# Space gate's logits by strips, late warm-up groups dropped, and VectorE weighs five of eight expert outputs in 21 of 25 pairs of tiles

**Profile.** The page is one execution under the profiler, slowest core; times in us unless marked ns, Lnnn a source line. Parts: engine busy times, 40 slices in busy tenths (PEclk is TensorE's granted clock), DMA queues, the critical chain, the costliest instruction groups (busy, mean ns, idle before and its releaser), DMA issues. The chain is left out here.

```text
span 227.7 us, 4810 instructions; the slowest of 8 cores (226.8 to 227.7 us)
## 1 busy us (share of the span) xinstructions
PE 210.1 (92%) x1568; PEld 167.7 (74%) x1568; DVE 166.0 (73%) x570; ACT 168.1 (74%) x441; POOL 142.6 (63%) x128
## 2 busy tenths in 40 slices
PE   6199899989999999999999999999979999999992
PEld 6175656759887886969969789877847666888882
DVE  2867879883244293742989766998999997999892
ACT  2167999878457798875978892668997998756760
POOL 4505549984216035191333379858949999999996
PEclk9999999999999999999999999999999999999999
DMA  6999910000000000000000000101010111101121
GB/s 147 284 250 409 289 46 3 0 0 3 0 3 0 3 1 3 0 4 1 0 3 0 1 3 0 49 0 47 4 46 0 46 46 52 46 0 46 46 93 61
DMA packets 3864, 11.60 MB, mean 51 GB/s; under 512 B 432, under 2 KB 560, under 8 KB 3600
## 3 DMA queue, kind: packets, MB, share of 16 engines
q1 hardware_dynamic: 3840, 11.30, 15.4%
HBM read 8.08 MB, written 3.21 MB: 50 GB/s over the span
## 5 line engine op out<-in xcount | busy, mean ns | idle before, releaser
L698 ACT ACTIVATE part<-bank,gv 128x128 f32<-128x128 f32 x175 | 48.8, 388 | 11.4 <-POOL tok L518 4.5
L1265 DVE SCALAR_TENSOR_TENSOR part<-bank,gv,part 128x128 f32<-128x128 f32 x196 | 53.7, 341 | 2.3 <-ACT part L698 2.2
L960 PE MATMUL bank<-weh,xh 128*128 128x512 f32 x98 | 41.1, 420 | 2.9 <-DVE part L1265 2.3
L962 PE MATMUL bank<-weh,xl 128*128 128x512 f32 x98 | 38.7, 395 | 0.0
L961 PE MATMUL bank<-wel,xh 128*128 128x512 f32 x98 | 38.7, 395 | 0.0
L512 POOL TENSOR_TENSOR part<-part 128x512 f32<-128x512 f32 (+1 forms) x25 | 31.9, 1275 | 4.1 <-DVE part L1265 4.1
L529 ACT ACTIVATE j<-bank,small 32x384 f32<-32x384 f32 (+5 forms) x48 | 30.9, 676 | 1.8 <-PE bank L770 1.2
L854 PE MATMUL bank<-x1h,wch 128*128 128x256 f32 (+1 forms) x120 | 29.8, 286 | 0.6 <-ACT j L529 0.6
L855 PE MATMUL bank<-x1h,wcl 128*128 128x256 f32 (+1 forms) x120 | 29.2, 281 | 0.0
L960 PEld LDWEIGHTS bank<-weh,xh 128*128 128x128 f32 x98 | 18.4, 188 | 10.6 <-issue 5.5
L488 POOL TENSOR_TENSOR x1l<-tok,x1h 128x768 fp32r<-128x768 f32 x8 | 16.1, 2028 | 14.2 <-ACT x1h L615 14.2
(11 more groups left out here) (158 smaller groups left out, 477.2 us busy)
## 6 DMA issues: line engine op xcount, KB each, us to landing
out<-tok SPq DMA_DIRECT2D x12, 256.0 KB, 2.0
x_in<-in_x SPq DMA_DIRECT2D x4, 448.0 KB, 12.8
wcl_f<-in_wide SPq DMA_DIRECT2D x1, 1764.0 KB, 19.8
x_in<-in_x SPq DMA_DIRECT2D x4, 384.0 KB, 11.0
wggs<-in_wggs SPq DMA_DIRECT2D x1, 1200.5 KB, 14.8
wel_f<-in_expert SPq DMA_DIRECT2D x1, 512.0 KB, 15.3
xl_f<-in_expert_b SPq DMA_DIRECT2D x1, 512.0 KB, 17.0
small<-in_small SPq DMA_DIRECT2D x1, 356.5 KB, 8.1
```

What stands on the lines that cost most here:

```text
L698: last = nc.scalar.activation(part[:, place, e, :], bank(f"low{i}", u)[:, e * C:(e + 1) * C], ACT.Copy, scale=gv[u % 2][:, cell(i), e:e + 1])
L960: nc.tensor.matmul(dst, xh[o][:, own], weh[:, half], start=True, stop=False)
L962: return nc.tensor.matmul(dst, xl[o][:, own], weh[:, half], start=False, stop=True)
L1265: return nc.vector.scalar_tensor_tensor(out=sums[:, place, :], in0=src, scalar=weight[:, e:e + 1], in1=onto, op0=ALU.mult, op1=ALU.add)
```

**Timings so far.**

| | us |
|---|---|
| median of 3 runs | 230.14 (229.85 to 246.43) |
| the profiled execution | 229.52 |
| its span, slowest core | 227.7 |
| TensorE (PE) busy | 210.1 |
| VectorE (DVE) busy | 166.0 |
| ScalarE (ACT) busy | 168.1 |
| GpSimd (POOL) busy | 142.6 |
| chain that ended last: POOL | 23% of the span |

**Task.**

```python
def _cbr(y, Wc, s, b):            # 1x1 convolution, scale and shift, relu
    return relu(einsum('oc,bchw->bohw', Wc, y) * s + b)

# x: (64, 128, 28, 28); S = 784 pixels, IC = 32, IS = 196
def _L0_conv_ref(x, ...):
    theta, phi = _cbr(x, th_w, ...), _cbr(x, ph_w, ...)
    Gs = einsum('bci,bcj->bij', theta, phi)
    Gs_joint = _cbr(concatenate([transpose(Gs), Gs], 1), ggs_w, ...)
    g_xs = mean(_cbr(x, gxs_w, ...), axis=1)
    ys = concatenate([g_xs, Gs_joint], 1)
    W_ys = einsum('oc,bchw->bohw', ws2_w, _cbr(ys, ws1_w, ...)) * ws2_s + ws2_b
    x = sigmoid(W_ys) * x         # space gate: one logit for each pixel
    ...                           # the same once more over channels (thc, phc, ggc, gxc, wc1, wc2)
    return sigmoid(W_yc) * x

def _L0_ffn_ref(x, router_w, router_b, expert_w, expert_b):   # 8 experts of 128x128, top 2
    top_p, top_i = top_k(softmax(x @ router_w + router_b), 2)
    top_p = top_p / sum(top_p)
    expert_out = einsum('bnd,edc->bnec', x, expert_w) + expert_b
    return einsum('bnk,bnkc->bnc', top_p, take_along_axis(expert_out, top_i))

x = x + _L0_conv_ref(_ln_c(x), ...)
t = to_tokens(x)
t = t + _L0_ffn_ref(_ln_t(t), ...)
```

**Change tried.** Each unit's space logits were 14 TensorE issues with the hidden layer as stationary operand and one or two moving columns. Now the second-layer weights, padded to 32 columns, are stationary, and the hidden layer moves 256 columns at a time into four strips of 32 partitions. VectorE clamps the 128x256 strips into SBUF, a new step (`zt`) turns them back by two transposes, and ScalarE's exp reads the needed columns. The three groups of warm-up matmuls at the end of TensorE's list are gone. ScalarE weighs three outputs instead of four, and VectorE five, in ten more pairs of tiles (21 instead of 11); such a pair needs two GpSimd additions, not three. The orders of all engines and the bank list are written anew; of them the diff below shows only parts, among them the loads.

```diff
 DS, DC = (1 + IS) // 4, (1 + IC) // 4
-WARM_UP = 0
 FILL = 4
-FILLS = 6
+FILLS = 3
 E = 8
 HALF = E // 2
 
-BY_ACT = ("343443", "444444", "334434", "3443333")
+BY_ACT = ("333343", "343434", "333333", "3333333")
...
-SEXP, SONE = slice(16, 16 + TILES), slice(32, 32 + TILES)
+SEXP, SONE = slice(0, GRID), slice(GRID, 2 * GRID)
...
-                  ("wc1_s", 1), ("wc1_b", 1), ("wc2_f", 1), ("ws2", PAIR), ("ws2_rest", 1), ("pref", E),
+                  ("wc1_s", 1), ("wc1_b", 1), ("wc2_f", 1), ("ws2", 32), ("ws2_rest", 32), ("pref", E),
...
 SP_ORDER = """
-load.0/0 load.1/0 load.0/1 small_in/0 load.1/1 wggs_in/0 load.0/2 load.1/2 expert_in/0 wide_in/0 load.1/3 load.0/3
+load.0/0 load.1/0 load.0/1 load.1/1 small_in/0 wggs_in/0 load.0/2 load.1/2 load.0/3 wide_in/0 load.1/3 expert_in/0
 store.0/0 store.1/0 store.2/0 store.0/1 store.1/1 store.2/1 store.0/2 store.1/2 store.2/2 store.0/3 store.1/3
 store.2/3 store.3/3
 """
...
-fill.0/0 fill.1/0 y.0.0/0 fill.2/0 y.1.0/0 y.0.1/0 y.1.1/0 tp.0/0 tp.1/0 tt.0/0 tt.1/0 gx/0 mix/0 y.0.0/1 y.1.0/1
...
-low.10/3 high.10/3 low.11/3 high.11/3 low.12/3 high.12/3 fill.3/0 fill.4/0 fill.5/0
...
+fill.0/0 fill.1/0 fill.2/0 y.0.0/0 y.1.0/0 y.0.1/0 y.1.1/0 tp.0/0 tp.1/0 tt.0/0 tt.1/0 gx/0 mix/0
+y.0.0/1 y.1.0/1 y.0.1/1 y.1.1/1 joint.0.0/0 joint.0.1/0 joint.1.0/0 joint.1.1/0 tp.0/1 tp.1/1 hid.0/0 y.0.0/2 tt.0/1
+tt.1/1 y.1.0/2 hid.1/0 gx/1 mix/1 zs/0 y.0.1/2 y.1.1/2 zt/0 joint.0.0/1 joint.0.1/1 joint.1.0/1 joint.1.1/1 centre/0
...
-        sz, gain = sb("sz", [T, TILES]), sb("gain", [T, TILES])
+        zt, gain = sb("zt", [T, 2 * T]), sb("gain", [T, GRID])
...
             def space_exp(u):
-                need(act, "szlogit_ready", u, 1)
-                nc.scalar.activation(bank("zs", u)[:, SEXP], sz[:, :], ACT.Exp).then_inc(sem("sexp_ready"), 1)
+                need(act, "zt_filled", u, 1)
+                turned = bank("zs", u)[:, 2 * T:4 * T].rearrange("p (t g s) -> p g t s", t=2, g=4)[:, :, :, 0:PAIR]
+                by_tile = bank("zs", u)[:, SEXP].rearrange("p (g t b) -> p g t b", g=4, t=2)
+                nc.scalar.activation(by_tile, turned, ACT.Exp).then_inc(sem("sexp_ready"), 1)
...
             def space_logit(u):
...
                 need(pe, "hid_ready", u, 2)
                 free(pe, "zs", u)
-                for j in range(NT):
-                    nc.tensor.matmul(bank("zs", u)[:, PAIR * j:PAIR * j + PAIR], hid[:, j * T:(j + 1) * T], part_of("ws2"),
-                                     start=True, stop=True)
-                last = nc.tensor.matmul(bank("zs", u)[:, LAST:TILES], hid_rest[:, :, :], part_of("ws2_rest"), start=True,
-                                        stop=True)
-                last.then_inc(sem("zs_filled"), 1)
+                for g in range(3):
+                    nc.tensor.matmul(bank("zs", u)[32 * g:32 * g + 32, 0:2 * T], part_of("ws2"),
+                                     hid[:, 2 * T * g:2 * T * g + 2 * T], start=True, stop=True)
+                twice = hid_rest.rearrange("k r c -> k (r c)").unsqueeze(1).to_broadcast([128, 2, T])
+                nc.tensor.matmul(bank("zs", u)[96:128, 0:2 * T], part_of("ws2_rest"), twice, start=True, stop=True)\
+                    .then_inc(sem("zs_filled"), 1)
+
+            def space_turn(u):
+
+                need(pe, "szlogit_ready", u, 1)
+                for t in range(2):
+                    last = nc.tensor.transpose(bank("zs", u)[:, 2 * T + T * t:3 * T + T * t], zt[:, T * t:T * t + T], ident)
+                last.then_inc(sem("zt_filled"), 1)
 
...
             def space_clamp(u):
 
                 need(dve, "zs_filled", u, 1)
-                need(dve, "sexp_ready", u - 1, 1)
-                nc.vector.tensor_scalar(sz[:, :], bank("zs", u)[:, 0:TILES], CLAMP, None, ALU.min)\
+                need(dve, "zt_filled", u - 1, 1)
+                nc.vector.tensor_scalar(zt[:, :], bank("zs", u)[:, 0:2 * T], CLAMP, None, ALU.min)\
                     .then_inc(sem("szlogit_ready"), 1)
 
```

More of the change, by code:

```diff
@@ L127 @@
-x_low.1/3 add.2/2 x_low.2/3 add.3/2 x_low.3/3 add.4/2 add.5/2 add.0/3 add.1/3 add.2/3 add.3/3 add.4/3 add.5/3 add.6/3
+x1_low.0/0 x1_low.1/0 rstd1.2/3 tp_low.0/2 tp_low.1/2 x1_low.0/1 x1_low.1/1 x2_add/0 rstd2.2/0 x_low.0/0 x1_low.0/2
+x1_low.1/2 x_low.1/0 tp_low.0/3 tp_low.1/3 x2_add/1 rstd2.2/1 x_low.2/0 add.0/0 x1_low.0/3 x1_low.1/3 x2_add/2
+x_low.3/0 rstd2.2/2 add.1/0 x_low.0/1 add.2/0 add.3/0 x_low.1/1 add.4/0 x_low.2/1 x_low.3/1 add.5/0 add.0/1 x2_add/3
+add.1/1 x_low.0/2 add.2/1 rstd2.2/3 add.3/1 x_low.1/2 add.4/1 x_low.2/2 add.5/1 add.0/2 add.1/2 x_low.3/2 x_low.0/3
@@ L128 @@
+x_low.1/3 add.2/2 x_low.2/3 add.3/2 add.4/2 add.5/2 add.0/3 add.1/3 x_low.3/3 add.2/3 add.3/3 add.4/3 add.5/3 add.6/3
 """
 ACT_ORDER = """
[L130 to L133, removed]
@@ new lines @@
+tp_high.1/0 gx_relu.0/0 gx_relu.1/0 y_copy.0.0/1 y_copy.1.0/1 y_copy.0.1/1 y_copy.1.1/1 joint_relu.0.0.0/0
+joint_relu.0.0.1/0 joint_relu.0.1.0/0 joint_relu.0.1.1/0 joint_relu.1.0.0/0 tp_relu.0/1 tp_relu.1/1 joint_relu.1.0.1/0
+joint_relu.1.1.0/0 joint_relu.1.1.1/0 norm1_high/2 tp_high.0/1 hid_relu.0/0 hid_relu.1/0 y_copy.0.0/2 tp_high.1/1
+gx_relu.0/1 gx_relu.1/1 space_exp/0 y_copy.1.0/2 y_copy.0.1/2 y_copy.1.1/2 joint_relu.0.0.0/1 joint_relu.0.0.1/1
+joint_relu.0.1.0/1 joint_relu.0.1.1/1 joint_relu.1.0.0/1 joint_relu.1.0.1/1 x1_high.0/0 joint_relu.1.1.0/1
@@ new lines @@
+joint_relu.1.1.1/1 tp_relu.0/2 x1_high.1/0 hid_relu.0/1 rest_high/0 hid_relu.1/1 tp_relu.1/2 tp_high.0/2 chan_relu.0/0
+chan_relu.1/0 gram_copy.0/0 gram_copy.1/0 tp_high.1/2 space_exp/1 jc_relu/0 chan_relu.2/0 x1_high.0/1 x1_high.1/1
+hc_relu/0 channel_exp/0 rest_high/1 y_copy.0.0/3 cg_rest/0 gx_relu.0/2 gx_relu.1/2 y_copy.1.0/3 norm1_high/3
+chan_relu.0/1 chan_relu.1/1 joint_relu.0.0.0/2 joint_relu.0.0.1/2 joint_relu.0.1.0/2 joint_relu.0.1.1/2
+joint_relu.1.0.0/2 joint_relu.1.0.1/2 joint_relu.1.1.0/2 joint_relu.1.1.1/2 y_copy.0.1/3 hid_relu.0/2 gram_copy.0/1
@@ new lines @@
+y_copy.1.1/3 norm2_high/0 tp_relu.0/3 hid_relu.1/2 y2_copy.0/0 tp_relu.1/3 gram_copy.1/1 y2_copy.1/0 y2_copy.2/0
+y2_copy.3/0 chan_relu.2/1 space_exp/2 jc_relu/1 logit_copy/0 x_high.0/0 gx_relu.0/3 x1_high.0/2 x1_high.1/2
+rest_high/2 hc_relu/1 x_high.1/0 gx_relu.1/3 router_exp/0 x_high.2/0 channel_exp/1 cg_rest/1 tp_high.0/3 tp_high.1/3
+chan_relu.0/2 gate_low.0/0 chan_relu.1/2 joint_relu.0.0.0/3 joint_relu.0.0.1/3 joint_relu.0.1.0/3 joint_relu.0.1.1/3
+gram_copy.0/2 joint_relu.1.0.0/3 joint_relu.1.0.1/3 joint_relu.1.1.0/3 norm2_high/1 joint_relu.1.1.1/3 gate_low.1/0
@@ new lines @@
+chan_relu.2/2 hid_relu.0/3 gram_copy.1/2 hid_relu.1/3 y2_copy.0/1 y2_copy.1/1 y2_copy.2/1 jc_relu/2 y2_copy.3/1
+space_exp/3 gate_low.2/0 logit_copy/1 hc_relu/2 x1_high.0/3 x1_high.1/3 channel_exp/2 cg_rest/2 rest_high/3
+gate_low.3/0 gate_low.4/0 x_high.3/0 x_high.0/1 router_exp/1 chan_relu.0/3 gate_low.5/0 x_high.1/1 gate_low.6/0
+gate_low.7/0 chan_relu.1/3 gate_low.8/0 x_high.2/1 norm2/2 chan_relu.2/3 gate_low.9/0 gate_low.10/0 gram_copy.0/3
+norm2_high/2 gram_copy.1/3 x_high.3/1 gate_low.11/0 jc_relu/3 gate_low.0/1 gate_low.1/1 hc_relu/3 channel_exp/3
@@ new lines @@
+gate_low.2/1 cg_rest/3 gate_low.3/1 y2_copy.0/2 gate_low.4/1 x_high.0/2 gate_low.5/1 y2_copy.1/2 y2_copy.2/2
+y2_copy.3/2 gate_low.6/1 x_high.1/2 gate_low.7/1 gate_low.8/1 logit_copy/2 x_high.2/2 gate_low.9/1 gate_low.10/1
+gate_low.11/1 norm2/3 router_exp/2 y2_copy.0/3 norm2_high/3 gate_low.0/2 x_high.3/2 gate_low.1/2 y2_copy.1/3
+gate_low.2/2 gate_low.3/2 gate_low.4/2 x_high.0/3 gate_low.5/2 y2_copy.2/3 y2_copy.3/3 gate_low.6/2 x_high.1/3
+logit_copy/3 gate_low.7/2 gate_low.8/2 router_exp/3 x_high.2/3 gate_low.9/2 gate_low.10/2 gate_low.11/2 gate_low.0/3
@@ L163 @@
[L163 to L172, removed]
@@ new lines @@
+gx/3 logit/0 mix/3 hc/1 rlogit/0 low.0/0 cz/1 chan.0/2 cgb/1 chan.1/2 joint.0.0/3 joint.0.1/3 joint.1.0/3 joint.1.1/3
+gram/2 chan.2/2 high.0/0 gram_turn/2 low.1/0 low.2/0 y2.0/1 hid.0/3 hid.1/3 high.1/0 y2.1/1 y2.2/1 zs/3 jc/2 y2.3/1
+zt/3 high.2/0 logit/1 hc/2 rlogit/1 low.3/0 cz/2 high.3/0 low.4/0 high.4/0 cgb/2 chan.0/3 chan.1/3 low.5/0 low.6/0
+high.5/0 low.7/0 low.8/0 high.6/0 chan.2/3 high.7/0 gram/3 low.9/0 low.10/0 low.11/0 high.8/0 high.9/0 gram_turn/3
+high.10/0 high.11/0 high.0/1 low.0/1 jc/3 low.1/1 hc/3 high.1/1 cz/3 low.2/1 y2.0/2 high.2/1 low.3/1 cgb/3 high.3/1
@@ new lines @@
+y2.1/2 y2.2/2 low.4/1 high.4/1 low.5/1 high.5/1 y2.3/2 low.6/1 high.6/1 logit/2 low.7/1 low.8/1 high.7/1 low.9/1
+rlogit/2 low.10/1 low.11/1 high.8/1 high.9/1 high.10/1 low.0/2 high.11/1 y2.0/3 high.0/2 low.1/2 high.1/2
+high.2/2 low.2/2 low.3/2 y2.1/3 low.4/2 high.3/2 low.5/2 low.6/2 y2.2/3 high.4/2 y2.3/3 high.5/2 high.6/2 logit/3
+rlogit/3 low.7/2 low.8/2 high.7/2 high.8/2 low.9/2 high.9/2 low.10/2 high.10/2 low.11/2 high.11/2 low.0/3 low.1/3
+low.2/3 low.3/3 high.0/3 high.1/3 high.2/3 high.3/3 low.4/3 low.5/3 high.4/3 low.6/3 high.5/3 low.7/3 low.8/3 high.6/3
@@ L177 @@
```

(64 more changed lines are left out.)

58 lines of the change are left out of this document (10 added, 48 removed).

**Predicted.** TensorE sets the pace from 20 to 140 us, VectorE becomes the bound from 140 to 220. Minus 3.2 (logits), minus 1 to 2 (gaps), plus 0.7 (start), plus 1 to 2 (VectorE): about 3 us less, 227.2 us, range 223.8 to 231.0.

**Effect.** The edit hardly moved the run time (-0.23%).

The changed kernel takes 229.36 us (median of 22 runs) against 230.02 us, a ratio of 0.9977 with a 95% interval of 0.9967 to 0.9988: half a microsecond less, clear of the noise by its interval, where three were forecast. The comparisons here leave disturbed runs out.

What follows compares the result with a forecast made beforehand.

Steps and rivals of the forecast that it cites:

- The side: Whole kernel: faster, about 3 us less; chances 0.24 faster by over 2%, 0.72 within 2%, 0.04 slower by over 2%.
- minus 3.2: Logits of all units on TensorE: the strips save 0.8 us a unit, 3.2 us in all.
- minus 1 to 2: TensorE's gaps, 2.9 us between 160 and 190 us: 1 to 2 us less.
- plus 0.7: Start of the kernel: small weights load behind one more part of the images, 0.7 us more.
- plus 1 to 2: From 140 to 220 us: VectorE fills up, adding 1 to 2 us.
- The saved time passes through whole: Sum for the kernel: TensorE's 3.2 us saved on the logits is counted in full as less time.
- The start costs 0.5 to 1 us: Start: small weights load later, which may delay the first transpose by 0.5 to 1 us.
- Strips save TensorE 0.8 us a unit: Each unit's logits: 14 issues take some 1.6 us; eight strip issues 0.55 and two transposes 0.2.
- The longer way to the gain is covered by matmuls put between: From logit to gain: clamp, turn and exp are covered by other matmuls; no size given.
- VectorE becomes the bound from 140 us on: From 140 to 220 us: VectorE gets some 6 us more with 5.2 free; TensorE's gaps mostly move to VectorE waits.
- VectorE's 5.5 us: Ten more pairs with three outputs on ScalarE: 20 more weighings on VectorE, 274 ns each, plus 5.5 us.
- Warm-up groups at the end are off the path: End of TensorE's list: the dropped warm-up groups run after the last product; no time given.

Runs made afterwards that it cites:

- the repeated run: The changed kernel, unchanged, run again beside the kernel before on the second set's chip: 228.35 us, ratio 0.9939 (0.9924 to 0.9953).

**Why the prediction was right and wrong.**

The forecast was 227.2 us, 3 us less than the 230.14 us known then; the kernel took 229.36 us against 230.02 us. The side and the range held, the size did not: by the ratio of 0.9977 it gained 0.5 us. **The main cause is that about 1.5 us of the time that TensorE saved came back as waits: from unit 0's first joint matmul to the end the changed kernel was 1.8 us shorter, where 3.2 was forecast. The second is TensorE's granted clock on one die, some 0.9 us.** The sum itself was off by half a microsecond: its terms (minus 3.2, minus 1 to 2, plus 0.7, plus 1 to 2) add up to minus 2.5 at their middles, not 3.

- **The saved time passes through whole: this step failed.** The prediction took minus 3.2 us for the logits, and let TensorE's gaps come out at nothing (minus 1 to 2 for the gaps, plus 1 to 2 for a full VectorE). Up to unit 0's first joint matmul (step `joint` in TensorE's list) both kernels give TensorE the same work, but for the place of one warm-up group. On cores that kept their full clock, the part from there to the end took 200.7 us where the kernel before took 202.4. In it TensorE's busy time fell by 2.9 us, near the forecast, but its idle time rose from 5.2 to 6.7 us, and only 0.5 us came back behind the last product (6.5 us from 7.0). Two waits that grew are those for ScalarE's router logits (1.1 us) and for its hidden layer of the channel gate (0.8 us), neither above 0.2 us before.
- **TensorE's rate is taken as fixed: this failed on one die.** The prediction had no term for it. In the comparison that gave 229.36 us, the cores of one die had granted clocks of 0.81 in stretches within 139 to 154 and 204 to 223 us. From the first joint matmul to the end, the two cores with one such stretch took 201.3 us and the two with both 202.8 and 203.0, where the other die took 200.7. By median over 22 runs, the slowest core of that die took 227.5 us, of the other 226.1, and the device time is that of the slowest core. On a chip where no core had such a stretch the same kernel gained 1.3 us (228.35 against 229.68), a ratio of 0.9939 instead of 0.9977; the difference, 0.9 us of 230, is the estimate of what the slower die cost. The Trainium skill, TensorE: Matmul & The Clock Gate, section "Seeing it yourself", says that a peak-current limiter takes a whole die to 13/16 of its clock once three of its cores run dense matmuls. The 0.81 on all four cores of one die agrees; here it came on one die only and for part of the dense stretch. It also cost the new orders more. In profiles of the kernel before with only the strips, or only the shares, the die with stretches at 0.81 had them only from 199 to 201 us on and lost at most 1.0 us. Three profiles of kernels with the new orders had such a die; on ten of its twelve cores it had one more stretch, from 138 to 140 us until 151 to 155, and these ten lost 1.9 to 3.2 us. Why the clock fell there was not isolated.
- **The start costs 0.5 to 1 us: the size about held, the way did not.** The prediction gave this for a later first transpose. It was 1.1 us later on the profiled core (11.7 instead of 10.6 us), but that is not what costs: with the small weights loaded earlier again it came at 10.7 to 11.3 us and unit 0's joint matmuls no sooner. TensorE does all warm-up matmuls by 5.4 us, idles for 6.3, and works at half speed until 15.4 to 20.5 us (17.7 in the mean), where the kernel before was back at full speed at 13.9 to 16.8 us (15.3). Against that, the changed kernel no longer does a warm-up group of 1.9 us behind its first transposes. The longer half-speed stretch and the missing group nearly cancel on the middle core: the first joint matmul starts at 25.1 us against 24.9, and at 24.5 in the repeated run's profile. But the cores spread more, 23.8 to 26.2 us against 24.2 to 25.2, and the lead or lag is still there at the end (spans 224.4 and 226.6 us on the die at full clock). On the chip without stretches at 0.81 the middle core gained 1.8 us and the device time 1.3; the difference, some 0.5 us, is an estimate of what the start cost there. The Trainium skill, TensorE: Matmul & The Clock Gate, section "What's actually happening", says that throttled is the default state and activity lifts it; the half-speed rows behind idle time agree.

With TensorE kept busy until the small weights land, and nothing else altered, the changed kernel took 227.3 us, where it took 228.35 us and the kernel before 229.68 us on the same chip. This 1.05 us is there to be had, but it is not part of what the forecast missed: the kernel before starts its real work at half speed too, and how much it would gain by the same warm-up was not run.

The other steps:

- **Strips save TensorE 0.8 us a unit: right.** Eight issues took 0.57 us where 14 took 1.6. Putting the old logits back into the changed kernel cost 2.5 us (230.86 against 228.35), against the 3.2 of the sum.
- **"The longer way to the gain is covered by matmuls put between": true in part, and of the new order only.** The strips alone in the old order gave 230.56 against 230.62 us: TensorE saved 2.8 us and waited 2.0 us more on the way to the channel stage (1.3 us for the low half of x1, from 0.2). In the new order the strips save 3.7 us of busy time and add 1.1 us of idle time. The prediction took this from the diff without asking which order makes it true.
- **VectorE becomes the bound from 140 us on: wrong.** Old shares in the changed kernel left VectorE busy for 69.8 us from 140 to 220 us, the new ones for 75.2 (75.0 in the kernel before), and yet the old shares cost 1.3 us (229.62 against 228.35). The error was to add VectorE's 5.5 us to its busy time and not to count what it waited for: with four outputs on ScalarE it waits 4.8 us for ScalarE in the last third, with three 1.4 us. Under the old orders the same shares left the device time as it was (230.53 against 230.62 us), but cost the cores at full clock 0.6 us (227.8 against 227.2).
- **Warm-up groups at the end are off the path:** they ran behind the last product. No run tested them alone.

The parts do not add up one by one. From the first joint matmul to the end, at full clock, the kernel before took 202.4 us; with the new shares 203.1; with new shares, orders, loads and warm-up groups, but the old logits, 203.2; with the strips too, which is the changed kernel, 200.7. By another way: with the strips alone 202.4; with strips, orders, loads and warm-up groups, but the old shares, 202.0; with the new shares too 200.7. So strips, shares and orders earn 1.8 us together and at most 0.4 us before the last of them is in. What stays open is which of the moved steps makes the new order pay, and what the orders are worth with neither strips nor new shares; no run had that.
